# Up projection with the expert's weights as stationary operand, split per slot, and slots of two token tiles

**Profile.** One profiled execution on the slowest core, in us unless ns is written; L12 is line 12 of the kernel. 1 busy time (PEld: TensorE's weight loads), 2 busy tenths in 40 slices (PEclk: granted clock), 3 DMA queues, 4 the chain that ended last, 5 costly groups with the idle time before them and its releaser, 6 DMA issues.

```text
span 935.7 us, 21477 instructions
## 1 busy us (share of the span) xinstructions
PE 899.0 (96%) x5850; PEld 812.2 (87%) x5851; DVE 473.4 (51%) x1443; ACT 465.2 (50%) x1101; POOL 548.4 (59%) x488
## 2 busy tenths in 40 slices
PE   9999999999749999999999999999999999999994
PEld 8999999998548888888888888888888888888883
DVE  5788888878454444444533433434433434333331
ACT  4788888777644434344433444443444343444341
POOL 2225888778826777777555555555555455555552
PEclk9999999999779999999999999999999999999998
DMA  8773866655533554555333333333333333333331
GB/s 292 243 243 114 106 117 117 100 112 98 135 74 52 56 56 53 56 52 54 61 56 52 56 51 55 56 53 50 55 54 56 56 51 56 53 53 56 56 51 22
DMA packets 66829, 75.85 MB, mean 81 GB/s; under 512 B 10967, under 2 KB 58199, under 8 KB 66784
## 3 DMA queue, kind: packets, MB, share of 16 engines
q0 software_dynamic: 30160, 35.69, 26.9%
q1 hardware_dynamic: 36624, 39.61, 17.7%
HBM read 39.87 MB, written 35.40 MB: 80 GB/s over the span
## 4 chain that ended last, share of the span: by engine, by line
PE 88%; POOL 4%; DMA 3%; issue 2%; DVE 1%; ACT 1%; POOLq 0%; DVEq 0%; ACTq 0%
PE bank_r L1315 24%; PE bank_g L1315 23%; PE bank_x L1315 20%; PE bank_v L1460 6%; PE bank_m L1403 4%; PE bank_v L1315 4%; PE bank_v L1443 3%; POOL table L599 2%; DMA table<-kept,kept 2%; PE bank_x L1351 1%; PE bank_m L1409 1%; DMA xg<-tokens,kept 1%; POOL packed L650 1%; POOL packed L647 1%; PE bank_r L1356 0%
## 5 line engine op out<-in xcount | busy, mean ns | idle before, releaser
L640 POOL DMA_INDIRECT out<-y,kept x135 | 215.0, 1592 | 175.1 <-ACT y L848 87.6
L1263 DVE TENSOR_TENSOR ht_lo<-bank_v,ht_hi 128x512 fp32r<-128x512 f32 x135 | 93.4, 692 | 209.4 <-ACT ht_hi L821 209.4
L630 POOL DMA_INDIRECT xg<-tokens,kept x135 | 134.3, 995 | 104.8 <-issue 56.2
L1267 DVE TENSOR_TENSOR h<-bank_g,h 128x512 f32<-128x512 f32 x135 | 93.4, 692 | 178.3 <-PE bank_g L1315 178.3
L1315 PE MATMUL bank_r<-w_hi,ht_hi 128*128 x540 | 164.3, 304 | 10.8 <-DVE w_lo L883 9.4
L1315 PE MATMUL bank_r<-w_hi,ht_lo 128*128 x540 | 153.3, 284 | 0.0
L1315 PE MATMUL bank_r<-w_lo,ht_hi 128*128 x540 | 153.1, 283 | 0.0
L848 ACT ACTIVATE y<-bank_r,kept 128x256 f32<-128x256 f32 x135 | 64.1, 475 | 170.7 <-DMA out<-y,kept 124.2
L825 ACT ACTIVATE h<-bank_x 128x512 f32<-128x512 f32 x135 | 80.7, 598 | 90.7 <-PE bank_x L1315 90.6
L1315 PE MATMUL bank_x<-up_hi,xgt_hi 128*128 x270 | 117.7, 436 | 1.0 <-DVE xgt_lo L1134 1.0
L753 ACT CAST xgt_hi<-bank_v 128x256 fp32r<-128x256 f32 x135 | 50.5, 374 | 135.8 <-PE bank_v L1443 135.8
(11 more groups left out here) (170 smaller groups left out, 1905.6 us busy)
## 6 DMA issues: line engine op xcount, KB each, us to landing
x_in<-in_x SPq DMA_DIRECT2D x32, 256.0 KB, 6.7
up_raw<-in_w SPq DMA_DIRECT2D x16, 512.0 KB, 5.8
out<-x SPq DMA_DIRECT2D x32, 256.0 KB
tokens<-xn SPq DMA_DIRECT2D x32, 256.0 KB
w_raw<-in_w SPq DMA_DIRECT2D x8, 512.0 KB, 6.6
xg<-tokens,kept POOLq DMA_INDIRECT x135
out<-y,kept POOLq DMA_INDIRECT x135
table<-kept,kept POOLq DMA_INDIRECT x96
```

Source lines behind the costliest of these rows:

```text
L630: pool.indirect_dma_start(xg[:, q, :], None, tokens_dram[0:rows, :], bass.IndirectOffsetOnAxis(gather_id[:, s.place(4):s.place(4) + 1], 0)) \
L640: pool.indirect_dma_start(out[:, :], bass.IndirectOffsetOnAxis(scatter_id[:, s.place(4):s.place(4) + 1], 0), y[:, q, :], None, compute_op= ...
L1263: dve.tensor_tensor(ht_lo[:, :, :], ht_ps, ht_hi[:, :, :], ALU.subtract).then_inc(htlo_ready, 1)
L1267: dve.tensor_tensor(h[:, :], up3_ps[:, :], h[:, :], ALU.mult).then_inc(h_ready, 1)
```

**Starting point.**

| what | before |
|---|---|
| median of 3 runs (lowest to highest) | 939.95 us (937.49 to 939.97) |
| the profiled execution | 937.57 us, span 935.7 us |
| busy share: PE, DVE, ACT, POOL | 96%, 51%, 50%, 59% |
| PE share of the chain that ended last | 88% |
| PE busy from 300 to 900 us (expert slots) | all of it, granted clock 1.00 |
| DVE, ACT busy from 400 to 600 us | 82.7 us, 80.5 us of 200 |
| PE idle from 240 to 320 us, by releaser | 9.4, 5.0, 2.4, 1.0, 0.8 us |
| silu on 128x512 (ACT) | mean 598 ns |
| cast of `ht_hi`, 128x512 (ACT); of `xgt_hi`, 128x256 (ACT) | mean 581 ns; 374 ns |
| gate product or `ht_lo`, 128x512 (DVE); `xgt_lo`, 128x256 (DVE) | mean 692 ns; 426 ns |
| split of one weight block of 128x1024 | 1.05 us on ACT for hi, 1.24 us on DVE for lo |

**Task.**

```python
x = x + gnn(layernorm(x), adj, Wq, Wk, Wv)   # per batch: (x Wq' Wk x') * adj', row-normalized, times x Wv'
xt = layernorm(x)                            # 8192 tokens
top_vals, top_idx = top_k(xt @ Wg + bg, 2)   # 8 experts, two per token
gate = softmax(top_vals)
for each expert:                             # W1, W3: 256 x 512; W2: 512 x 256
    h = silu(xt @ W1) * (xt @ W3)
    y += gate * (h @ W2)
x = x + y
```

**Change tried.** The up weights are loaded but no longer split ahead. In each slot ScalarE and VectorE split the expert's W1 and W3 blocks (128x1024 each) into one of two fixed buffers, one slot ahead. These weights are now the stationary operand and the tokens stream: a pair slot has 256 tokens, a single slot 128. `h` comes out with hidden features on partitions, and its transposes are gone. There are 57 pair slots and then 21 single slots, the same 135 tiles of 128 tokens. W2 is now split whole during the graph layer. The first up products are issued before the last graph work is drained, and the planning of slots is extended to two kinds of slots.

```diff
+    PAIRS = -(-(TOP_K * TOKENS - EXPERTS * (2 * P - 1)) // (2 * P))
+    SINGLES = (TOP_K * TOKENS - PAIRS * 2 * P + EXPERTS * (P - 1)) // P
...
             # TensorE
-                if d.within(SLOTS):
-                    for c in range(HC):
-                        mm = pe.transpose(ht_ps[:, c, :], h[:, chunk(c)], ident[:, :])
-                    mm.then_inc(ht_done, 1)
-                    for c in range(DC):
-                        cols = bass.ds(w + c * HID, HID)
-                        mm = product(up1_ps[:, :], (xgt_hi[:, c, :], xgt_lo[:, c, :]), (up_hi[:, cols], up_lo[:, cols]),
-                                     c == 0, c == DC - 1)
+            def up_products(s, n):
+                q, each = s.no.place(2), 2 // s.halves
+                hi, lo = up_hi[q], up_lo[q]
+                wait(pe, xgtlo_ready, s.no.value(1, 1))
+                wait(pe, uplo_ready, s.no.value(2, n + 1))
...
+                for b in range(s.halves):
+                    to = part_of(s, (up1_ps, up3_ps)[n], b)
+                    for c in range(HC // s.halves):
+                        cols = chunk(b * (HC // s.halves) + c)
+                        for e in range(DC):
+                            mm = product(to[:, c, :], (hi[:, n, e, cols], lo[:, n, e, cols]),
+                                         (xgt_hi[:, e, 0:s.tokens], xgt_lo[:, e, 0:s.tokens]), e == 0, e == DC - 1)
+                    mm.then_inc((up1_done, up3_done)[n], each)
...
+            def expert_step(s):
+                this, prev, nxt = slot(s), slot(s - 1), slot(s + 1)
+                if this.real:
+                    if not this.first:
+                        up_products(this, 0)
+                    up_products(this, 1)
+                if nxt.real:
+                    transpose_x(nxt)
...
+                if prev.real:                       # down products, 12 per tile
...
             # ScalarE
+            def split_up(s, n):
+                at = act.snap(expert_at, min_val=0, max_val=(E - 1) * WEIGHTS)
+                act.copy(up_hi[s.no.place(2)][:, n, :, :].rearrange("p c n -> p (c n)"),
+                         up_raw[:, bass.ds(at + n * E * WEIGHTS, WEIGHTS)]).then_inc(uphi_ready, 1)
...
+                if split:
+                    read_expert(nxt)
+                    split_up(nxt, 0)
+                for b in range(this.halves if this.real else 0):
+                    silu(this, b)
+                    if split and b == 0:
+                        split_up(nxt, 1)
...
+                if this.real:
+                    round_h(this, 0)
+                if nxt.real:
+                    transposed(nxt)
+                if this.real and this.halves == 2:
+                    round_h(this, 1)
...
+                if prev.real:
+                    for t in range(prev.halves):
+                        result(prev, t)
...
             # VectorE
+                if nxt.real and not s.is_step(0):
+                    read_expert(nxt)
+                    split_up(nxt, 0)
+                    split_up(nxt, 1)
+                for b in range(this.halves if this.real else 0):
+                    gated(this, b)
...
+                if nxt.real:
+                    transposed(nxt)
+                for b in range(this.halves if this.real else 0):
+                    rest_of_h(this, b)
```

More of the change, by code:

```diff
@@ L37, in value, with rounds, __init__, half @@
         return self.i * (scale * self.unroll) + (scale * self.base + plus)
-    def before(self, ring=1):
+    def rounds(self, ring):
         if self.i is None:
             return self.base // ring
+        assert self.unroll % ring == 0
         return self.i * (self.unroll // ring) + self.base // ring
     def place(self, ring):
+        assert self.i is None or self.unroll % ring == 0
         return self.base % ring
-    def within(self, n):
-        return self.i is not None or 0 <= self.base < n
     def is_step(self, n):
         return self.i is None and self.base == n
[L54 to L63, removed]
+class Slot:
+    def __init__(self, no, pairs, slots):
+        self.no, self.real, self.first = no, 0 <= no.base < slots, no.is_step(0)
+        self.halves = 2 if no.base < pairs else 1
+        self.tokens = self.halves * P
+        self.at = Index(2 * no.base, no.i, 2 * no.unroll) if no.base < pairs else no + pairs
+    def half(self, t=0):
+        return self.at + t
+def rolled_segments(parts):
+    segments, at = [], 0
+    for _, last, rolled in parts:
+        end = at + (last - at) // UNROLL * UNROLL if rolled else last
+        if end > at:
+            segments.append((at, end, rolled))
+        at = end
+    return segments
 def wait(eng, sem, count):
@@ L203, in graph_and_experts @@
[L203 to L213, removed]
@@ new lines, in graph_and_experts @@
+        w2_hi = Area(down_at, DOWN)("w2_hi", [P, DOWN // 4], F32R)
+        w2_lo = Area(down_at + DOWN, DOWN)("w2_lo", [P, DOWN // 4], F32R)
+        w2_raw = Area(down_at + DOWN, DOWN)("w2_raw", [P, DOWN // 4])
+        up_hi, up_lo = [], []
+        for q in range(2):
+            area = Area(fixed_at + q * FIXED, FIXED)
+            up_hi.append(area(f"up_hi{q}", [P, 2, DC, HID], F32R))
+            up_lo.append(area(f"up_lo{q}", [P, 2, DC, HID], F32R))
+        area = Area(slot_at, SLOT)
+        xg = area("xg", [P, 4, D])
@@ L217, in graph_and_experts @@
+        xgt_hi = area("xgt_hi", [P, DC, 2 * P], F32R)
+        xgt_lo = area("xgt_lo", [P, DC, 2 * P], F32R)
+        h = area("h", [P, HC, 2 * P])
+        h_hi, h_lo = [], []
+        for q in range(2):
+            h_hi.append(area(f"h_hi{q}", [P, HC, 2 * P], F32R))
+            h_lo.append(area(f"h_lo{q}", [P, HC, 2 * P], F32R))
+        y = area("y", [P, 4, D])
         ident = keep("ident", [P, P])
@@ new lines, in graph_and_experts @@
+        rel_sq = area("rel_sq", [P, NT, NODES])
+        v = area("v", [P, NT, DX])
+        sq_sum = area("sq_sum", [P, NODES])
+        area = Area(slot_at + XG + XGT + 3 * H, 2 * H)
+        for q in range(2, XR):
+            x_in[q] = area(f"x_in{q}", [P, NT, PITCH])
+        xn2 = Area(slot_at + XG + XGT + 5 * H, XG)("xn2", [P, 2, NT, D])
+        large = Area(free_at, keep_at - free_at)
+        x_in[1] = large("x_in1", [P, NT, PITCH])
+        x1 = large("x1", [P, 2, NT, PITCH])
+        logit = large("logit", [P, 2, GT, E])
@@ L268, in graph_and_experts @@
+        match = large("match", [P, GT, E])
+        chosen = large("chosen", [P, TOP_K, GT, E])
+        top = large("top", [P, TOP_K, GT])
+        first = large("first", [P, TOP_K, GT])
+        either = large("either", [P, GT + 1, E], BF16)
+        rank = match
         packed = Packed("packed", large.at, (large.end - large.at) // 4)
@@ L416, in graph_and_experts, with xgt_ps @@
         rank_ps = bank_s[:, 64:64 + (GT + 1) * E].rearrange("p (t e) -> p t e", t=GT + 1)
[L417 to L422, removed]
+        byslot_ps = [bank_s[:, 144 + 96 * c:144 + 96 * c + max(SA, SB)] for c in range(2)]
+        assert max(SA, SB) <= 96
+        up1_ps = [bank_x, bank_g]
+        up3_ps = [bank_v[:, 512 * b:512 * b + 512] for b in range(2)]
+        down_ps = [bank_m[:, 512 * b:512 * b + D] for b in range(2)]
+        def xgt_ps(s):
+            bank = bank_x if s.first else bank_r
+            return bank[:, 0:DC * s.tokens].rearrange("p (c n) -> p c n", c=DC)
         x_rows = x.rearrange("b (t p) d -> b p t d", p=P)
@@ L438, in graph_and_experts @@
         PIECE = 512
-        PIECES = (2 * E + SPLIT) * WEIGHTS // PIECE
+        PIECES = E * WEIGHTS // PIECE
         PER_LOAD = WEIGHTS // PIECE
[L441 to L445, removed]
+        RAW_LOADS = 3 * E
+        PIECE_FIRST = 3
         def pieces_of(k):
-            return range(min(PIECES, pieces_until(k)), min(PIECES, pieces_until(k + 1)))
+            i = k - PIECE_FIRST
+            return range(max(0, i), min(PIECES, i + 1))
@@ L469, in graph_and_experts @@
[L469 to L476, removed]
@@ new lines, in graph_and_experts, with slot, added_until, chunks @@
+        assert NAME_B + 2 < MAIN
+        def slot(step):
+            return Slot(step, PAIRS, SLOTS)
+        def added_until(s):
+            if s.halves == 2:
+                return slot(s.no - 1).half().value(16)
+            return s.half().value(16, -32 if s.at.base % 2 == 0 else -48)
+        def chunks(s, b):
+            each = HC // s.halves
+            return slice(b * each, (b + 1) * each)
+        def part_of(s, ps, b):
+            return ps[b][:, 0:512].rearrange("p (c n) -> p c n", n=s.tokens)
@@ new lines, in slot_steps, with is_late, late_number @@
+        def slot_steps(eng, body):
+            for first_s, last_s, rolled in SEGMENTS:
+                if rolled:
+                    with eng.Fori(0, (last_s - first_s) // UNROLL) as i:
+                        for u in range(UNROLL):
+                            body(Index(first_s + u, i, UNROLL))
+                else:
+                    for k in range(first_s, last_s):
```

(176 more changed lines are left out.)

579 lines of the change are left out of this document (239 added, 340 removed).

**Forecast.** The prediction took TensorE to bound the expert slots, with a chain across engines making it wait in singles. From 940 us, pairs gave -39, singles +67 and the change of stages -15: 953 us, range 915 to 1000 us.

**Effect.** Run time went up by 6.9%.

The changed kernel takes 1002.46 us (998.48 to 1007.68, 4 runs) against 938.72 us (936.54 to 939.97): 1.0685 times the kernel before, 95% interval 1.0627 to 1.0743, slower by 64 us.

A forecast was written before the change was run, and what follows sets the result against it.

The forecast's parts named there:

- the sum: Whole kernel: 940 - 39 (pairs) + 67 (singles) - 15 (change of stages) = 953 us.
- A product of 128 columns takes 0.11 us, and there are 48: Single slots: 48 stationary weight loads set the pace, 0.11 us each by estimate, so up1 takes 2.6 us.
- A chain on the side engines makes TensorE wait in each single: Single slots: engine order makes a chain of 8.1 us against 4.84 us; 21 singles cost 67 us more.
- The clock: Single slots: the prediction names no fall of TensorE's clock and gives it no term in its sum.
- Pairs gain 39 us: 57 pair slots: about 9.0 us each against 9.68 us for two old slots, 39 us less.
- The change of stages gains 15 us: Change of stages: the 9.4 us W2 split wait and part of the waits around it go, about 15 us.
- a single would be bound by TensorE alone and end near 914 us: Singles, faster rival: chain overlaps, loads take 0.09 us, 6.2 us a single, 28 us more in all; faster outcomes 0.26.
- a product of 128 columns pays the plain float32 pace of 0.23 us: Singles, slower rival: 128-column products take about 0.23 us each, kernel near 1066 us, chance 0.13.

**Why the prediction was wrong.**

The forecast was 953 us, slower, with a range of 915 to 1000 us; the change measured 1002.46 us, slower by 64 us. The direction was right and so was the main cause: the 21 slots of one tile. A single takes 9.1 us on average (20 steps in 182.2 us) where a slot before takes 4.85 us (20 in 96.9 us), 85 us in all, more than the whole difference of 66.6 us between the two profiled spans. What failed is the sum around it: it took full clock for the singles although it had TensorE wait in each (19 us), it took TensorE alone as the bound of the pairs (18 us), and it put too much gain on the change of stages (14 us in the profiled execution). Up1 and up3 are the products with W1 and W3.

- **A product of 128 columns takes 0.11 us, and there are 48: right.** The prediction took the load of the stationary weights as the pace. Measured are 0.11 us, against 0.12 us at 256 columns and 0.229 us at 512. A single thus needs 916.85 - 911.46 = 5.4 us for what 12 products of 512 columns do in 2.75 us. With 12 wide products in place of the 48 (and the transposes this calls for left out), a kernel without gaps went from 952.3 to 927.2 us, 0.9881 times the kernel before. The missing transposes would take some 9 us, so that a working kernel of this kind would be about level with the one before, an estimate. The Trainium skill, "TensorE: Matmul & The Clock Gate", section "LDWEIGHTS (loading the stationary operand)", gives a load's time as its columns over 1.2, which is 107 ns for 128 columns; the spacing of 0.11 us agrees, while the trace's own load records last 0.20 us and overlap. That it is the load and not another cost of each product that sets this floor, no run separates.
- **A chain on the side engines makes TensorE wait in each single: right in size and path, for a single at full clock.** The forecast was 8.1 us, through up1, silu, split of the next W3 weights, gate product, cast of `h`, cast and subtraction of the next tokens; measured are 8.12 us (by its own numbers 21 singles cost 21 x (8.1 - 4.84) = 68 us more, where the sum has 67). In these singles the gate product starts as the weight split ends. With 12 wide products in place of the 48 and the order left alone, up3 was out of the way, the gate product still waited for the weight split, and a single took 6.97 us; the predicted chain with the shorter up1 gives 6.9 us. What it did not see is that the 48 products let up3 end only 0.1 to 0.2 us before the weight split, so that taking the split away alone would gain about that much, an estimate. With the next tokens split before `h` is multiplied and cast, either path is short enough: TensorE was never idle, a single took 6.98 us and the kernel 952.3 us. The gaps cost 8.12 - 6.98 = 1.14 us in each of 18 steps, 20.5 us.
- **The clock: missed, about 19 us.** The sum took full clock for all slots. After, it falls to half (the 1.2 GHz level) five times in the singles; the 18 steps from the third single's transposes on take 165.3 us where 18 x 8.12 = 146.2 us would do. Both the order change (no gaps, clock 1.00) and products of 256 columns (gaps left, clock 1.00, 981.0 us) keep it up. So neither the gaps nor the narrow products brought it down alone; with longer gaps and products of 512 columns it fell twice. The sum put this term at nothing without a reason; it is the largest miss, by a little.
- **Pairs gain 39 us: mis-sized, 21 us.** The step of 9.0 us is right where nothing else is going on: 9.07 us from 500 to 780 us. But from about 330 to 480 us a step takes 9.3 to 10.2 us, once 12.6 us, beside the late table stores on GpSimd, and the mean over 54 pairs is 9.31 us. The prediction checked VectorE and ScalarE for room and not GpSimd. GpSimd's six instructions of such a step (two table stores, two gathers, two adds) follow each other without a pause beyond 0.3 us and take 9.57 us; in an execution in which they took 8.97 us the steps were 9.07 us. Moving VectorE's wait for the adds behind the token split brought nothing (953.1 against 952.3 us), so that wait was not the source. That GpSimd's queue is, the rows say; no run tested it by itself.
- **The change of stages gains 15 us: too much.** In the profiled execution it gained 1 us, in those of five kernels with the same program up to there 7.5 to 12.4 us. The 9.4 us wait for the W2 split went, but TensorE waited 5.9 us for the split of the second slot's tokens, with the weight splits and routing on the same engines, and 6.8 us for a gather (5.0 us before). The graph steps of the profiled execution also wait more (TensorE busy 111.9 us from 120 to 240 us, against 117.0 us before); loading the weights twice as early left this undecided.
- **The rivals.** That a single would be bound by TensorE alone and end near 914 us did not come: TensorE alone needs 6.98 us, not 6.2 us. That a product of 128 columns pays the plain float32 pace of 0.23 us is refuted by the 0.11 us; the 1066 us given for it is also some 13 us more than 48 x 0.23 us a single gives in the prediction's own sum.

The terms as measured: -1 for the start, -21 for the pairs, +85 for the singles and +4 for the end, 66.6 us. Of the 85, about 43 are the narrow products, 3 down products owed by the pairs, 20 the gaps and 19 the clock.

**What to carry to other kernels.**

Before an operand is made stationary, count the products and ask how many columns stream past each load: halving them from 256 to 128 took the pace only from 0.12 to 0.11 us, so a short remainder slot costs TensorE less in the orientation that streams the wide operand (2.75 us and 0.44 us of transposes here, against 5.4 us). When a step gets a new order, follow what the next step's first product needs through each engine's queue, and put that work ahead of what is only needed a step later. Count every engine's queue against the new, shorter step, also one that was not the bottleneck before: here GpSimd. A wait that moves with its instruction is a symptom; test it before counting its microseconds as gain.

**What the runs showed of the hardware.**

- Products of fp32r operands, each with a new 128x128 stationary operand, follow each other every 0.11 us at 128 columns, 0.12 us at 256 and 0.229 us at 512.
- The clock fell to half five times in singles whose TensorE was idle about 0.9 us in 8.1 us with products of 128 columns (granted clock 0.85 from 780 to 900 us). It did not with gaps of 0.6 to 1.25 us and 256 columns (1.00), nor with narrow products and no gap (1.00), and twice with 32 us idle in 120 us and 512 columns (0.97). The Trainium skill, "TensorE: Matmul & The Clock Gate", section "HAM oscillation — how this bites in real kernels", tells of falls from waits between groups of products; in these runs much the same waits brought falls with one width of products and none with the other, which that section does not tell.
- The falls differ from execution to execution: the same singles took 182.2 us in the change as made and 189.6 us, with longer falls, in the kernel with early weight loads.
- GpSimd's gathers and table stores took mostly 1.0 us each and its adds 1.6 to 2.5 us, with 0.3 us between two instructions; six of these filled pair steps of 9.0 to 10.0 us.
